# Zero rows up to 128 for the narrow TensorE operands, with the engines' orders changed, in an mLSTM and mixture-of-experts block

## What was changed

Operands of 3, 27 and 64 rows become operands of 128 rows whose further rows are zero (for `ones3` and `a_rows` one operand has ones there and the other zeros). Two memsets more stand in DVE's `start`, and `down` of item 0 waits for them. The engines' lists are ordered anew; the lags of the steady lists are all one or two lower because the lists begin at another piece. In the lists, DVE's `bias` moves from behind `score1` of item 0 to ahead of `score0`, POOL's `we_lo` from ahead of `rs_b` of item 1 to behind `y` of item 1, and ACT's second `we_hi` goes ahead of `exp0` of item 1.

```diff
-PE_ORDER = [("hT", 3), ("X1", 5), ("arg1", 2), ("down", 3), ("q", 3), ("kv", 3), ("pv0", 2), ("X2", 5), ("X3", 5),
-            ("oT", 4), ("X4", 5), ("qk1", 2), ("wo", 4), ("X5", 5), ("pv1", 2), ("X6", 5), ("arg0", 1), ("X7", 5),
-            ("h2T", 4), ("gate", 4), ("sc_a", 3), ("sc_b", 3), ("X0", 4), ("state", 1), ("pt_a", 3), ("qk0", 1),
-            ("pt_b", 3), ("val_a", 3), ("val_b", 3), ("lgT", 4)]
+PE_ORDER = [("pv1", 1), ("X6", 4), ("X7", 4), ("arg0", 0), ("h2T", 3), ("sc_a", 2), ("sc_b", 2), ("state", 0),
+            ("gate", 3), ("pt_a", 2), ("X0", 3), ("pt_b", 2), ("val_a", 2), ("val_b", 2), ("lgT", 3), ("qk0", 0),
+            ("hT", 1), ("X1", 3), ("arg1", 0), ("down", 1), ("q", 1), ("kv", 1), ("X2", 3), ("pv0", 0), ("X3", 3),
+            ("oT", 2), ("X4", 3), ("qk1", 0), ("wo", 2), ("X5", 3)]
...
-DVE_HEAD = [("start", 0), ("stat", 0), ("xn", 0), ("stat", 1), ("stat", 2), ("xn", 1), ("row_abs", 0), ("stat", 3),
-            ("xn", 2), ("row_scan", 0), ("row_m", 0), ("xn", 3), ("score0", 0), ("mask", 0), ("score1", 0),
-            ("bias", 0), ("row_abs", 1), ("cell", 0), ("x1", 0), ("row_scan", 1), ("norm", 0), ("score0", 1),
+DVE_HEAD = [("start", 0), ("stat", 0), ("xn", 0), ("stat", 1), ("xn", 1), ("stat", 2), ("row_abs", 0), ("xn", 2),
+            ("stat", 3), ("row_scan", 0), ("xn", 3), ("row_m", 0), ("bias", 0), ("score0", 0), ("mask", 0),
+            ("score1", 0), ("row_abs", 1), ("cell", 0), ("x1", 0), ("row_scan", 1), ("norm", 0), ("score0", 1),
             ("hT_lo", 0), ("row_m", 1)]
...
-             ("row_a", 1), ("y", 0), ("off", 1), ("keys", 2), ("rs_a", 1), ("we_lo", 0), ("en", 2), ("rs_b", 1),
-             ("we_lo", 1)]
...
+             ("en", 1), ("row_a", 1), ("off", 1), ("rs_a", 1), ("keys", 2), ("rs_b", 1), ("y", 1), ("we_lo", 0),
+             ("we_lo", 1), ("en", 2)]
...
-        ones3 = sb("ones3", [3, P], BF16)
+        ones3 = sb("ones3", [P, P], BF16)
...
-        wu_lo = sb("wu_lo", [L, 2 * D], F32R)
+        wu_lo = sb("wu_lo", [P, 2 * D], F32R)
...
-        bias3 = sb("bias3", [3, NB], BF16)
+        bias3 = sb("bias3", [P, NB], BF16)
...
-        m_rows = sb("m_rows", [32, NH, S], BF16)
-        a_rows = sb("a_rows", [32, S], BF16)
+        m_rows = sb("m_rows", [P, NH, S], BF16)
+        a_rows = sb("a_rows", [P, S], BF16)
...
                     dve.memset(lg_t[:, :], 0.0)
+                    dve.memset(wu_lo[L:P, :].bitcast(F32), 0.0)
+                    dve.memset(bias3[:, :], 0.0)
                     dve.memset(wg_raw[:, :, :], 0.0).then_inc(zeroed_dve, 1)
...
                     if b == 0:
+                        pe.wait_ge(zeroed_dve, 1)
                         pe.wait_ge(w_lo_ready, 1)
...
-                        pe.matmul(bank[:, :], dt[0:L, tk], wu_lo[:, :], start=False, stop=False, skip_group_check=True)
+                        pe.matmul(bank[:, :], dt[:, tk], wu_lo[:, :], start=False, stop=False, skip_group_check=True)
...
-                                      a_rows[0:SLOPE + 3, j * P:(j + 1) * P],
-                                      m_rows_v[0:SLOPE + 3, :, hh, j * P:(j + 1) * P], start=(j == 0), stop=False,
+                                      a_rows[:, j * P:(j + 1) * P],
+                                      m_rows_v[:, :, hh, j * P:(j + 1) * P], start=(j == 0), stop=False,
```

More of the change, by code:

```diff
@@ L30 @@
-PE_TAIL = []
[L31 to L39, removed]
@@ L40 @@
-ACT_TAIL = []
[L41 to L45, removed]
@@ new lines @@
+PE_HEAD = [("gw", 0), ("ctxT", 0), ("xT", 0), ("gates", 0), ("xT", 1), ("ctxT", 1), ("gates", 1), ("ctxT", 2),
[3 rows of a table added]
+PE_TAIL = []
+ACT_ORDER = [("pt_hi_a", 2), ("soft_b", 2), ("pt_hi_b", 2), ("exp0", 0), ("lg_t", 3), ("hT_hi", 1), ("lg_exp", 3),
+             ("dt_hi", 1), ("exp1", 0), ("q_hi", 1), ("kv_hi", 1), ("oT_hi", 2), ("pv_out0", 0), ("pv_out1", 0),
+             ("h2", 2), ("h2_hi", 2), ("soft_a", 1)]
+ACT_HEAD = [("gw", 0), ("x_out", 0), ("ctx_out", 0), ("gates_out", 0), ("ctx_out", 1), ("x_out", 1), ("row_exp", 0),
+            ("gates_out", 1), ("ctx_out", 2), ("x_out", 2), ("row_wg", 0), ("row_out", 0), ("ctx_out", 3),
+            ("tanh", 0), ("x_out", 3), ("weights", 0), ("gates_out", 2), ("exp0", 0), ("gates_out", 3), ("exp1", 0),
+            ("pv_out0", 0), ("pv_out1", 0), ("we_hi", 0), ("row_exp", 1), ("we_hi", 1), ("exp0", 1), ("row_wg", 1),
+            ("hT_hi", 0), ("dt_hi", 0), ("exp1", 1), ("q_hi", 0), ("kv_hi", 0), ("pv_out0", 1), ("pv_out1", 1),
+            ("row_out", 1)]
@@ new lines @@
+ACT_TAIL = []
+DVE_ORDER = [("x2", 3), ("E5", 4), ("base", 3), ("E6", 4), ("cell", 1), ("h2_lo", 3), ("x1", 1), ("max_a", 2),
+             ("max_b", 2), ("norm", 1), ("E7", 4), ("pt_lo_a", 2), ("sum_a", 2), ("pt_lo_b", 2), ("sum_b", 2),
+             ("o_a", 2), ("o_b", 2), ("lg_max", 3), ("score0", 0), ("hT_lo", 1), ("gate", 3), ("dt_lo", 1), ("E0", 3),
+             ("mask", 0), ("E1", 3), ("q_lo", 1), ("kv_lo", 1), ("E2", 3), ("E3", 3), ("oT_lo", 2), ("E4", 3),
+             ("score1", 0)]
@@ L49 @@
+DVE_HEAD = [("start", 0), ("stat", 0), ("xn", 0), ("stat", 1), ("xn", 1), ("stat", 2), ("row_abs", 0), ("xn", 2),
+            ("stat", 3), ("row_scan", 0), ("xn", 3), ("row_m", 0), ("bias", 0), ("score0", 0), ("mask", 0),
+            ("score1", 0), ("row_abs", 1), ("cell", 0), ("x1", 0), ("row_scan", 1), ("norm", 0), ("score0", 1),
             ("hT_lo", 0), ("row_m", 1)]
 DVE_TAIL = []
-POOL_ORDER = [("y", 3), ("rms", 4), ("off", 2), ("keys", 1), ("rs_a", 2), ("en", 1), ("rs_b", 2)]
-POOL_HEAD = [("start", 0), ("rstd", 0), ("consts", 0), ("rstd", 1), ("rstd", 2), ("row_a", 0), ("rstd", 3),
-             ("keys", 0), ("en", 0), ("w_lo", 0), ("off", 0), ("keys", 1), ("rs_a", 0), ("en", 1), ("rs_b", 0),
-             ("row_a", 1), ("y", 0), ("off", 1), ("keys", 2), ("rs_a", 1), ("we_lo", 0), ("en", 2), ("rs_b", 1),
-             ("we_lo", 1)]
+POOL_ORDER = [("rms", 3), ("off", 1), ("rs_a", 1), ("keys", 0), ("rs_b", 1), ("y", 1), ("en", 0)]
@@ L56 @@
+POOL_HEAD = [("start", 0), ("rstd", 0), ("rstd", 1), ("consts", 0), ("rstd", 2), ("rstd", 3), ("row_a", 0),
+             ("keys", 0), ("en", 0), ("w_lo", 0), ("off", 0), ("rs_a", 0), ("keys", 1), ("rs_b", 0), ("y", 0),
+             ("en", 1), ("row_a", 1), ("off", 1), ("rs_a", 1), ("keys", 2), ("rs_b", 1), ("y", 1), ("we_lo", 0),
+             ("we_lo", 1), ("en", 2)]
 POOL_TAIL = []
-SP_ORDER = [("rows", 1), ("qkv", 2), ("vals", 0), ("out", 4), ("x", 0), ("o", 2)]
+SP_ORDER = [("vals", 1), ("x", 1), ("out", 5), ("o", 3), ("rows", 1), ("qkv", 2)]
@@ L58 @@
 SP_HEAD = [("start", 0), ("gates", 0), ("weights", 0), ("rows0", 0), ("we", 0), ("gates", 1), ("vals", 0), ("x", 0),
-           ("rows", 0), ("vals", 1), ("bias", 0)]
+           ("bias", 0)]
 SP_TAIL = []
@@ L627, in run @@
                         ins = pool.tensor_tensor(
-                            wu_lo[:, :].rearrange("p (r c a) -> p a r c", a=2, c=H)[:, k],
+                            wu_lo[0:L, :].rearrange("p (r c a) -> p a r c", a=2, c=H)[:, k],
                             wu_raw[0:L, :].rearrange(order, a=2, d=HD)[:, k],
```

## What the kernel has to compute

```python
# mLSTM cell, 8 heads of 32: q = layernorm(x), k = v = ctx
log_D = where(tril, cs[:, :, None] - cs[:, None, :], -inf) + ig[:, None, :]   # cs = cumsum(log_sigmoid(fg))
D_mat = exp(log_D - max(log_D))
C = (q @ k.T) / sqrt(32) * D_mat
h = C / (max(abs(C.sum(-1)), exp(-max_log_D)) + eps) @ v
x = x + tanh(g_xattn) * layernorm(h) * ln_scale
# attention over the 16 heads of each token, then 8 experts, on xl = layernorm(x)
h = rmsnorm(xl); q = h @ Wq + bq
kv = ((h @ Wdown + bdown) @ Wup + bup)          # inner width 64
x2 = xl + softmax(q k^T / 4 over heads) v @ Wo + bo
h2 = rmsnorm(x2); gate = softmax(h2 @ Wg + bg)
out = x + tanh(g_ffn) * (x2 + sum_e gate_e * (h2 @ We[e]))
```

## The kernel as it stood

| What | Value |
|---|---|
| Profiled execution | 435.39 us |
| Span of its trace | 433.6 us |
| Busy in the span: PE, PE weight load, DVE | 81%, 64%, 68% |
| Busy in the span: ACT, POOL | 28%, 29% |
| Mean granted clock of TensorE | 0.872 |
| Chain that ended last, by engine | PE 60%, DVE 20%, DMA 5%, issue 5% |
| PE busy from 20 to 163 us | 105.0 of 143 us |
| PE busy from 163 to 320 us | 148.2 of 157 us |
| PE busy from 320 to 434 us | 92.0 of 114 us |
| DVE busy from 200 to 320 us | 92.4 of 120 us |
| Granted clock, 200 to 360 us in four parts | 0.91, 0.96, 0.91, 0.91 |
| PE waiting for DVE `h2_lo`, 174 to 400 us | 11.8 us in 6 waits |

### One profiled run, no edit

The page is one execution under the profiler, slowest core; times in us unless marked ns, Lnnn a source line. Parts: engine busy times, 40 slices in busy tenths (PEclk is TensorE's granted clock), DMA queues, the critical chain, the costliest instruction groups (busy, mean ns, idle before and its releaser), DMA issues.

```text
span 433.6 us, 8589 instructions
## 1 busy us (share of the span) xinstructions
PE 352.6 (81%) x3278; PEld 276.9 (64%) x3292; DVE 296.6 (68%) x663; ACT 120.4 (28%) x253; POOL 124.6 (29%) x197
## 2 busy tenths in 40 slices
PE   1456964986589699989989998999899978967766
PEld 0344653584469587776877686778677766755644
DVE  5646168626954786798379868957995797756455
ACT  1247334314141323223132413231332122130020
POOL 3923614506721530360035004402420250100000
PEclk9998595656595699989699998989898989999899
DMA  4922513086037914913681374249035503953000
GB/s 130 298 82 40 171 25 75 13 121 51 26 36 131 81 16 110 97 33 45 137 62 50 49 124 52 56 89 103 2 69 130 47 25 32 140 26 51 26 24 24
DMA packets 138344, 31.43 MB, mean 72 GB/s; under 512 B 120496, under 2 KB 136112, under 8 KB 138304
## 3 DMA queue, kind: packets, MB, share of 16 engines
q1 hardware_dynamic: 137808, 30.75, 42.9%
q10 hardware_dynamic: 496, 0.13, 0.1%
HBM read 20.05 MB, written 10.49 MB: 70 GB/s over the span
## 4 chain that ended last, share of the span: by engine, by line
PE 60%; DVE 20%; DMA 5%; issue 5%; SPq 4%; ACT 3%; POOL 2%; POOLq 0%; DVEq 0%; ACTq 0%
PE w L1178 8%; PE bank_o L1313 7%; PE bank_x L1153 5%; PE bank_x L1154 5%; PE bank_x L1155 5%; PE bank_m L1299 4%; PE w L1153 4%; PE w L1154 3%; PE w L1155 3%; PE bank_o L1316 2%; DVE fbs L874 2%; PE w L1160 2%; PE w L1167 2%; SPq L469 2%; PE w L1261 2%
## 5 line engine op out<-in xcount | busy, mean ns | idle before, releaser
L1133 DVE SCALAR_TENSOR_TENSOR work<-bank_x,gate,work 128x256 f32<-128x256 f32 x128 | 61.1, 477 | 36.3 <-PE bank_x L1155 32.3
L1153 PE MATMUL bank_x<-we_hi,h_hi 128*128 128x512 f32 x128 | 57.7, 451 | 3.1 <-DVE work L1133 2.9
L707 POOL TENSOR_TENSOR gpw<-gmv 128x2 f32<-128x2 f32 x8 | 2.0, 247 | 185.7 <-DVE gmv L878 185.7
L1154 PE MATMUL bank_x<-we_lo,h_hi 128*128 128x512 f32 x128 | 52.7, 412 | 0.0
L1155 PE MATMUL bank_x<-we_hi,h_lo 128*128 128x512 f32 x128 | 52.3, 408 | 0.0
L1313 PEld LDWEIGHTS bank_o<-vals,cell 128*128 128x128 f32 x256 | 35.0, 216 | 4.2 <-issue 2.0
L1313 PE MATMUL bank_o<-vals,cell 128*128 128x33 f32 x256 | 35.6, 298 | 1.4 <-DVE cell L1044 1.4
L1153 PEld LDWEIGHTS bank_x<-we_hi,h_hi 128*128 128x128 f32 x128 | 25.9, 203 | 11.4 <-DVE work L1133 4.9
L1155 PEld LDWEIGHTS bank_x<-we_hi,h_lo 128*128 128x128 f32 x128 | 25.5, 199 | 6.1
L1154 PEld LDWEIGHTS bank_x<-we_lo,h_hi 128*128 128x128 f32 x128 | 26.0, 203 | 3.6
L1178 PE MATMUL w<-kv_all,pt_hi 128*32 128x128 f16 x512 | 23.4, 294 | 2.5 <-DVE pt_lo L1065 2.4
(11 more groups left out here) (238 smaller groups left out, 827.7 us busy)
## 6 DMA issues: line engine op xcount, KB each, us to landing
kv_dram<-kv_nat SPq DMA_DIRECT2D x8, 512.0 KB, 3.1
kv_all<-kv_dram SPq DMA_DIRECT2D x64, 64.0 KB, 4.4
vals<-in_ctx SPq DMA_DIRECT2D x16, 128.0 KB, 3.3
we_raw<-in_L_ffn_We SPq DMA_DIRECT2D x2, 1024.0 KB, 6.7
work<-in_x SPq DMA_DIRECT2D x8, 256.0 KB, 2.9
q_dram<-q_nat SPq DMA_DIRECT2D x8, 256.0 KB, 2.2
q_grp<-q_dram SPq DMA_DIRECT2D x8, 256.0 KB, 6.5
o_dram<-work SPq DMA_DIRECT2D x32, 64.0 KB, 4.1
```

The costliest lines, as they stand in the source:

```text
L1133: dve.scalar_tensor_tensor(out=acc[:, j, :], in0=bank_x[k % 2][:, u * D:(u + 1) * D], scalar=gate[:, j, ex:ex + 1], in1=(base if ex == 0 e ...
L1153: pe.matmul(dst, a_hi, b_hi, start=start, stop=False, skip_group_check=True)
L1154: pe.matmul(dst, a_hi, b_lo, start=False, stop=False, skip_group_check=True)
```

## A guess before measuring

From about 163 us on the prediction took TensorE to bound the kernel. 438.6 us less 9 for equal row numbers less 5 for the pieces moved in the head gave 424 us, with a range of 412 to 433 us.

## On the chip

Change in run time: -6.9%.

The changed kernel takes 407.71 us (median of 11 runs, 405.7 to 409.12) against 437.31 us before; the ratio is 0.931 with a 95% interval of 0.928 to 0.934. The forecast was 424 us with a range of 412 to 433 us: the direction was right, the gain of 29.6 us is twice the forecast. Some executions of a kernel are over 1.5% longer than its fastest, at a lower granted clock, and the ratios leave these out.

A forecast was written before the change was run, and what follows sets the result against it.

The forecast's parts named there:

- The term for the narrow products: Steady items on TensorE: equal row numbers save 1.8 us per item, 11 us over about six items, 9 counted.
- its direct price: TensorE per item: 0.9 us saved in kv, 0.5 in q's two biases, 0.4 in two decay pieces; 1.8 us together.
- The two items of the head give little: First two items: they mostly wait for others, so equal row numbers gain little there; no size given.
- The decay pieces: Two decay pieces per item, where 27 rows meet 128: equal rows save an estimated 0.4 us per item.
- The moved pieces: Head: moving the zeroing of keys and POOL's low expert weights saves 7.7 us together, of which 5 counted.
- The 3.44 us of zeroing the keys: Head: zeroing the keys' second half leaves the chain of waits when moved ahead of score0, where DVE is nearly idle.
- The 4.2 us forecast for the two DVE instructions of x1: Second item: the pair takes 5.13 us beside POOL's low expert weights, 0.89 elsewhere; with those weights later, the stretch leaves the chain.
- half turns up again: Head: half of the 7.7 us from the moved pieces likely returns as the next wait, so 5 us counted.
- The rival of the prediction: Each item: new orders make TensorE wait for DVE and ACT, clock halves in gaps; 440 us; slower by over 2%: 0.04.

## Looking back

### Why the prediction fell short

The main cause of the measured gain is the zero rows in kv and q, the products that make keys, values and queries: with all zero rows and the old orders the kernel took 412.2 us, with the decay products left at 27 rows 413.7 us, and with the new orders but without zero rows 432.7 us, against 437.3 us for the kernel before (438.9 us on the chip of the 413.7 us).

**The term for the narrow products, 9 us, is the step that failed; it measured 25.1 us.** It was six items at 1.8 us each, less what would reappear as a wait. The zero rows alone were worth 14.3 us over the five periods from the third kv to the eighth, and 9.6 us were there before, where the prediction put little. The prediction saw rightly that time goes where the number of rows changes, and its direct price was near: 1.8 us per item forecast, 0.4 us of it for the decay, and 1.42 us measured on TensorE for kv (2.35 to 1.47 us) and q (2.12 to 1.58 us). That changes cost by themselves is shown: with the long products at 128 rows and short ones of 64 rows and 4 columns put between them, 0.35 us went on each in kv, and the kernel took 429.3 us instead of 412.2 us. The Trainium skill, "TensorEngine Tiling (Array Packing)", section "Key Properties", says that a change of the tiling mode drains TensorE. The trace agrees in that products of 512 columns start 0.42 to 0.44 us apart beside a change of row number and 0.23 us apart elsewhere; the drain itself it does not show.

**What the term left out is the granted clock.** The sum took over the clock of the steady part, 0.91 to 0.96, and had no term for it. That clock is made of stretches at half clock, and three of the six kv from the third item on had one right behind them in the old kernel, without any pause in TensorE's records. With 128 rows in kv none of 24 had one, over four kernels. With the short inserted products it was one of six. So the falls go with the long products of few rows; the runs show that they go together, not how the chip decides. Their price shows period by period. Against the same periods with zero rows alone, the two of the kernel before without a fall behind kv are 1.6 us longer each (39.3 against 37.7 us), near the direct 1.42 us; the three with a fall are 4.9, 3.2 and 3.1 us longer. So of the 14.3 us (202.2 to 187.9 us) 7.1 us are five times the direct 1.42 us, 6.5 us are the falls, and 0.7 us stay unassigned. The falls last about 6.8, 3.4 and 3.4 us, and each costs about half its length. The mean clock hides this: the kernel with the inserted changes had 0.904 and the 17.1 us faster one without them 0.894.

**"The two items of the head give little" failed too.** By the third kv the zero rows alone are 9.6 us ahead (154.28 against 163.83 us), of which 1.2 us are there before the first product in question, so not theirs. From the first kv to the third item's first decay piece the old kernel needs 14.1 us, the one with zero rows 9.6 us. Most of the 9.6 us came without less time at half clock: up to the first kv, where 4.7 us are gained, both kernels spend 34.1 us at half clock, and from the first to the third kv the kernel with the decay at 27 rows spends 44.4 us at it like the kernel before, and is 3.2 us shorter. What half clock costs there is seen in the 16 products of cell and values right behind the first kv, in the kernel before and in the full change, with the same columns as in the timelines above:

```profile
86.80 3.02 PE L1313 MATMUL bank_o<-vals,cell 128*128 128x33 f32 x16
```

```profile
80.69 1.87 PE L1315 MATMUL bank_o<-vals,cell 128*128 128x33 f32 x16
```

Most of the first runs at half clock, the second does not. That the few rows caused it in the head is not shown. How the 9.6 us divide between TensorE's shorter pieces on the chain of waits and the clock was not measured further.

**The decay pieces, 0.4 us per item in the sum, gave nothing that shows.** A decay piece with expert products behind it takes 0.69 us on TensorE instead of 0.79 us, half of the 0.2 us forecast. Filling these pieces up as well moved 413.7 to 412.2 us, within the intervals.

**The moved pieces, 5 us forecast, were about right in size and wrong in parts.** On top of the zero rows the two moves took 412.2 to 406.1 us. The 3.44 us of zeroing the keys brought nothing there, since DVE waited for a DMA until 61.7 us with the move and without it. The 4.2 us forecast for the two DVE instructions of x1 beside POOL's low expert weights came out in full (5.20 to 0.88 us), and stayed. A second pair beside the second half of these weights, which the prediction did not list, gave 2.3 us more (3.18 to 0.88 us). The rule "half turns up again" was right for neither, so that the sum came near by some luck. The Trainium skill, "SBUF — State Buffer", section "SBUF: two separate sides", says that a DVE operation with two SBUF inputs and a GpSimd operation that reads SBUF exclude each other on a shared port for a whole instruction; the 5.20 us beside a POOL instruction of 4.83 us, and 0.88 us without it, agree with that.

**The rest of the new orders brought nothing measurable:** zero rows and the two moves alone took 406.1 us, the full change 407.7 us. The rival of the prediction, new waits of TensorE that eat the saving, did not come in a size that matters: in the steady part TensorE waited 14.0 us from 152 to 330 us after, 9.6 us of it for the exponentials, and 12.7 us from 163 to 360 us before, 9.9 us of it for the low half of h2.

### What to carry to other kernels

Where products of few rows stand among products of 128 rows on a busy TensorE, look at the starts of their neighbours and, at a resolution of 1 us, at the granted clock behind them. If both show a price, zero rows are cheap to try: here they needed two memsets, wider buffers and no more columns. Judge a half-clock stretch by what runs in it. Behind kv it slowed 512-column expert products. Behind the wait for the low half of h2, under the old orders with zero rows alone, it covered 96 small products that took 2.98 us at half clock and 2.99 us at full clock, and the period was 37.7 us with such a stretch and 37.6 us without it.

### What the runs showed of the hardware

- A product of 64 rows and only 4 columns put between products of 128 rows cost 0.35 us, more than a whole 512-column product at full clock (0.23 us between starts) and than a product of 128 rows and 33 columns with its own weights (0.12 us).
- From the third item on, the granted clock fell to half while TensorE's records show no gap, behind kv pieces with products of 3 and 64 rows, in half of 12 cases (two profiled executions); with 128 rows in 0 of 24 (four).
- Expert products of 512 columns start 0.23 us apart at full clock and 0.43 us apart at half.
